# Expert results scattered to node order and loaded back in large transfers; seams of the dense stage rearranged

**Profile.** One profiled execution on the slowest core, in us unless ns is written; L12 is line 12 of the kernel. 1 busy time (PEld: TensorE's weight loads), 2 busy tenths in 40 slices (PEclk: granted clock), 3 DMA queues, 4 the chain that ended last, 5 costly groups with the idle time before them and its releaser, 6 DMA issues. The chain is left out here.

```text
span 794.4 us, 14881 instructions
## 1 busy us (share of the span) xinstructions
PE 679.0 (85%) x5665; PEld 593.7 (75%) x5666; DVE 597.5 (75%) x941; ACT 462.1 (58%) x758; POOL 204.8 (26%) x187
## 2 busy tenths in 40 slices
PE   3999949999999999999999997889734899999500
PEld 3777709999999999999999995667422688888400
DVE  6577987888899999999999997877679633344354
ACT  4654779988888888888898853555531111111000
POOL 1700001211223222322223310011232322232474
PEclk9799968999999999999999998999975899999855
DMA  9111014111101110110100049501123455555587
GB/s 319 66 54 53 1 46 141 56 54 54 54 29 54 54 54 28 54 55 28 64 2 2 2 159 338 198 9 45 54 81 107 123 162 163 170 166 158 172 285 243
DMA packets 37962, 78.57 MB, mean 99 GB/s; under 512 B 4592, under 2 KB 5872, under 8 KB 37872
## 3 DMA queue, kind: packets, MB, share of 16 engines
q1 hardware_dynamic: 32224, 59.15, 21.1%
q0 software_dynamic: 5680, 18.62, 9.1%
HBM read 59.14 MB, written 20.45 MB: 100 GB/s over the span
## 5 line engine op out<-in xcount | busy, mean ns | idle before, releaser
L819 ACT ACTIVATE sg<-p_s,d_bias 128x512 fp8e4<-128x512 f32 x512 | 298.9, 759 | 42.7 <-PE p_s L1080 42.7
L1189 PE MATMUL p_acc<-uv,sg 128*128 128x195 bf16 x2048 | 257.4, 248 | 2.8 <-DVE sg L878 2.8
L1195 PE MATMUL p_acc<-uv,m 128*128 128x195 bf16 x2048 | 257.3, 248 | 0.0
L1189 PEld LDWEIGHTS p_acc<-uv,sg 128*128 128x128 fp8e4 x2048 | 180.6, 98 | 7.6 <-DVE sg L878 3.7
L1195 PEld LDWEIGHTS p_acc<-uv,m 128*128 128x128 fp8e4 x2048 | 180.0, 97 | 0.4 <-DVE m L883 0.3
L741 POOL TENSOR_TENSOR sums<-sums,scale 128x520 f32<-128x520 f32 x32 | 45.0, 1407 | 337.8 <-DVE sums L894 337.8
L878 DVE SCALAR_TENSOR_TENSOR sg<-sg,adj 128x512 uint32<-128x512 uint32 x128 | 113.7, 888 | 7.1 <-ACT sg L819 6.9
L883 DVE TENSOR_TENSOR m<-sg,adj 128x512 uint32<-128x512 uint32 x128 | 103.2, 807 | 4.4
L1351 ACT ACTIVATE xt_hi<-p_t 128x512 fp32r<-128x512 f32 x39 | 23.3, 598 | 119.0 <-PE p_t L1493 119.0
L894 DVE TENSOR_REDUCE sums<-p_acc 128x130 f32<-128x390 f32 x128 | 69.5, 561 | 24.3 <-PE p_acc L1195 18.2
L1436 DVE TENSOR_TENSOR ring<-p_y,eb_bc 128x512 f32<-128x512 f32 x39 | 27.0, 692 | 73.6 <-PE p_y L1507 72.9
(11 more groups left out here) (244 smaller groups left out, 958.9 us busy)
## 6 DMA issues: line engine op xcount, KB each, us to landing
adj_in<-in_adj_t SPq DMA_DIRECT2D x32, 512.0 KB, 3.6
y_d<-ring SPq DMA_DIRECT2D x39, 256.0 KB, 3.3
ew_raw<-in_expert_w SPq DMA_DIRECT2D x8, 1024.0 KB, 12.8
x<-in_x SPq DMA_DIRECT2D x4, 1024.0 KB, 8.1
xn_d<-num SPq DMA_DIRECT2D x4, 1024.0 KB, 5.3
out_x<-x SPq DMA_DIRECT2D x16, 256.0 KB, 4.0
xs<-in_x SPq DMA_DIRECT2D x3, 1024.0 KB, 10.3
eb_bc<-in_expert_b SPq DMA_DIRECT2D x8, 256.0 KB, 4.8
```

The costliest lines, as they stand in the source:

```text
L819: act.activation(sg[:, half % RH, g % GH, j, :], p_s[:, n % 2, :], ACT.Sign, bias=d_bias[:, t, h:h + 1], saturate=False).then_inc(sign_don ...
L1189: pe.matmul(p_acc[:, i, DXX // 2:DXX], sg[:, ring, g, j, here], uv[:, first + j, h, 1].rearrange("p k d -> p (k d)"), start=(first + j == ...
L1195: mm = pe.matmul(p_acc[:, i, 0:DXX // 2], m1[:, ring, g, j, here], uv[:, first + j, h, 0].rearrange("p k d -> p (k d)"), start=False, stop ...
```

**Old kernel.**

| what | value |
|---|---|
| time, median of 3 runs (lowest to highest) | 797.49 us (796.22 to 797.88) |
| the profiled execution: its own time; its span | 796.25 us; 794.4 us |
| TensorE busy; VectorE; ScalarE; GpSimd | 679.0; 597.5; 462.1; 204.8 us |
| HBM read; written | 59.14 MB; 20.45 MB |
| one gather issue on GpSimd, mean (39 of node rows) | 1024 ns |
| 16 transposes of the last chunk's normalized rows (timeline, at 581.30) | 3.36 us |
| bias add of one expert tile (128x512), mean | 692 ns |
| one mixing step (128x512), mean in the last 60 us | 751 ns |

**Task.**

```python
# N=2048 nodes, 512 features, 8 heads of 64; float32
def layer(x, adj, ...):
    x = x + gnn(layernorm(x), adj)       # masked attention, then four dense layers
    x = x + ffn(layernorm(x)[None])[0]
    return x
...
# inside gnn, behind the attention
out = relu(enc @ W1.T + b1)              # 512 -> 256
out = relu(out @ W2.T + b2)              # 256 -> 128
out = relu(out @ W3.T + b3)              # 128 -> 256
out = out @ W4.T + b4                    # 256 -> 512
...
# ffn: 8 experts of 512x512, the best 2 of each node
scores = maximum(x @ gate_W + gate_b, 1e-4)
p = softmax(scores)
_, topk_idx = top_k(p, 2)
w = maximum(p, 0.1)
w = w / sum of w over the 2 chosen
comb = where(chosen, w, 0)
y = einsum('bsd,edf->bsef', x, expert_W) + expert_b
out = einsum('bsef,bse->bsf', y, comb) / 2
```

**Change tried.** Weight cuts of the dense layers move from the end of the attention into its last steps, and the reductions of the last head are waited for one at a time. The cut of the first experts' low parts goes from VectorE to GpSimd, that of the high parts to an earlier place on ScalarE. The choice of experts runs per chunk (`choice`), and the gate's bias is added by ScalarE while it copies. Transposes of a chunk go by node tile, each behind its own norm. The routing finds two numbers per slot: the node, and (by a second product per matmul for the later choice) the row of a table in node order, two halves of 2048 rows, into which GpSimd scatters each tile's results (`to`); unused rows go behind the table. SyncE loads the first half in four transfers of 1 MB as soon as the tiles of all experts but the last are out, the second half in eight of 512 KB when all used tiles are out; VectorE mixes all of the first half, then the second.

```diff
@@ -86,7 +86,7 @@
 xn2_d = nc.dram_tensor("xn2_d", (N, F), F32).ap()
-y_d = nc.dram_tensor("y_d", (NS * P, F), F32).ap()
+yn_d = nc.dram_tensor("yn_d", (TOPK * N + NS * P, F), F32).ap()
 adj_tiles = adj_t.rearrange("(t p) i -> p t i", p=P)
...
@@ -213,7 +213,11 @@
         ew_raw = sb(lent, "ew_raw", [P, E, KF, F])
+    with ExitStack() as lent:
+        back1 = sb(lent, "back1", [P, NT, F])
     ew_lo = sb(lay, "ew_lo", [P, E, KF, F], F32R)
+    with ExitStack() as lent:
+        back0 = sb(lent, "back0", [P, NT, F])
     with ExitStack() as lent:
...
@@ -753,9 +755,8 @@
             for c in range(NC):
-                if c == NC - 1:
-                    pool.wait_ge(y_cut, 5 * NC)
-                    early_lo(3)
+                pool.wait_ge(y_cut, 5 * (c + 1))
+                early_lo(c)
                 pool.wait_ge(mean_s, TC * (c + 1))
...
@@ -796,12 +797,21 @@
                 act.wait_ge(y_cut, (c + 1) * 5 + 3 if c + 1 < NC else NC * 5)
-                act.activation(g_rows, p_m[0:E, 3, :], ACT.Copy).then_inc(gr_out, 1)
+                if c == 0:
+                    act.wait_ge(small_in, 48)
+                act.activation(g_rows, p_m[0:E, 3, :], ACT.Identity, bias=gb_col).then_inc(gr_out, 1)
 
...
                                ACT.Copy).then_inc(g_out, 1)
+
+            def weight_hi(*names):
+                for name in names:
+                    act.wait_ge(*raw_in[name])
+                    if name == "w4":
+                        act.wait_ge(b4_s, 5)
+                    act.activation(cut[name][0][:], raw[name][:], ACT.Copy).then_inc(raw_hi, 1)
 
...
@@ -845,6 +852,10 @@
                     exp_last(2)
+                if c < NC:
+                    if c == 1:
+                        act.wait_ge(enc_s, NT)
+                    early_hi(c)
                 if c:
...
@@ -996,9 +1003,12 @@
 
-            def early_lo(e):
-                dve.wait_ge(ewhi_a_s, e + 1)
-                dve.tensor_tensor(ew_lo[:, e], ew_raw[:, e], ew_hi[:, e].bitcast(F32), ALU.subtract).then_inc(ewlo_a_s, 1)
+            def choice(c):
+                dve.wait_ge(small_in, 48)
+                dve.wait_ge(g_out, c + 1)
+                for n, ins in enumerate(choose(dve, slice(c * TC, (c + 1) * TC), choice_gt, choice_eq)):
+                    ins.then_inc(choice_s, 1)
+                    dve.wait_ge(choice_s, CHOICE * c + n + 1)
 
...
@@ -1027,8 +1036,10 @@
                     divide(earlier, e_sb[:])
-                if n in (HEADS - 5, HEADS - 3):
-                    bias_parts((n - HEADS + 5) // 2)
+                if n in (HEADS - H, HEADS - H + 1):
+                    bias_parts(n - HEADS + H)
+                if n >= HEADS - 5 and n < HEADS - 2:
+                    weight_lo(*cut_at[n - HEADS + 5])
 
...
@@ -1048,6 +1059,8 @@
                     hidden_lo(c, 2, 0)
+                if 2 <= c < NC:
+                    choice(c - 2)
                 if c == 0:
...
@@ -1060,15 +1073,8 @@
                     layer_out(c)
-                if 1 <= c < NC:
-                    early_lo(c - 1)
-            tiles = slice(0, NT - TC)
-            dve.wait_ge(small_in, 48)
-            dve.wait_ge(g_out, NC - 1)
-            dve.wait_ge(mm_done, LAYERS * NC)
-            for n, ins in enumerate(choose(dve, tiles, choice_tmp[:, 0, :], choice_tmp[:, 1, :])):
-                ins.then_inc(choice_s, 1)
-                dve.wait_ge(choice_s, n + 1)
+            choice(NC - 2)
+            choice(NC - 1)
 
...
@@ -1104,16 +1110,19 @@
                     pe.wait_ge(raw_lo, len(layers))
-                    pe.wait_ge(acc_read, TC * HEADS)
                 if c:
...
                 for o in range(F1 // P):
+                    if c == 0:
+                        pe.wait_ge(acc_read, TC * (HEADS - 1) + o + 1)
                     product(p_m[:, o, :], "w1", o, KF, et_hi, et_lo,
...
                     pe.wait_ge(x2_s, c * TC)
+                else:
+                    pe.wait_ge(acc_read, TC * HEADS)
                 product(p_m[:, 2, :], "w2", 0, 2, y_hi, y_lo,
...
@@ -1143,13 +1152,14 @@
             def turn_norm(c):
-                pe.wait_ge(xn2_s, (c + 1) * TC)
                 if c + 1 < NC:
                     pe.wait_ge(e_lo, (c + 2) * KF)
-                for f in range(KF):
-                    for i in range(TC):
+                for i in range(TC):
+                    pe.wait_ge(xn2_s, c * TC + i + 1)
+                    for f in range(KF):
                         mm = pe.transpose(p_t[:, f, i * P:(i + 1) * P], spare(c)[:, i, f * P:(f + 1) * P], id_sb[:])
-                    mm.then_inc(turned2, 1)
+                        if i == TC - 1:
+                            mm.then_inc(turned2, 1)
 
...
@@ -1175,7 +1185,7 @@
                     ring = half % RH
-                    if n == HEADS - 1 and at == NHALF - 1:
+                    if n == HEADS - 1 and at == NHALF - 2:
                         turn_enc(0)
...
@@ -1301,14 +1312,22 @@
 
-            def body(s, k, r, last):
-                sp.wait_ge(y_s, s + 1 + XR)
-                sp.dma_start(y_d.rearrange("(s p) f -> s p f", p=P)[bass.ds(s, 1)].rearrange("a p f -> p (a f)"),
-                             y_ring[:, r, :]).then_inc(y_out[r], 16)
-
-            slot_tiles(sp, body)
+            by_tile = yn_d[0:TOPK * N, :].rearrange("(a t p) f -> a p t f", a=TOPK, p=P)
+            sp.wait_ge(sc_step, AT_STORES)
+            early, full = ([sp.value_load(stores[0:1, i, r:r + 1], min_val=16, max_val=16 * (NS // XR))
+                            for r in range(XR)] for i in range(2))
+            for r in range(XR):
+                sp.wait_ge(y_out[r], early[r])
+                sp.sem_inc(carried, 1)
+            for i in range(NT // G0):
+                sp.dma_start(back0[:, i * G0:(i + 1) * G0, :], by_tile[0][:, i * G0:(i + 1) * G0, :]).then_inc(back0_in[i], 16)
+            for r in range(XR):
+                sp.wait_ge(y_out[r], full[r])
+                sp.sem_inc(carried, 1)
+            for i in range(NT // G1):
+                sp.dma_start(back1[:, i * G1:(i + 1) * G1, :], by_tile[1][:, i * G1:(i + 1) * G1, :]).then_inc(back1_in[i], 16)
             for t in range(NT):
-                sp.wait_ge(mixed, 2 * t + 2)
+                sp.wait_ge(mixed, NT + t + 1)
                 sp.dma_start(out_tiles[:, t, :], x2[:, t, :]).then_inc(out_s, 16)
...
@@ -1316,26 +1335,27 @@
             pool.wait_ge(ids_done, 1)
-            for s in range(NS):
+            def gather(s):
                 if s >= XR:
...
 
-            pool.wait_ge(sc_step, AT_STORES)
-            full = [pool.value_load(stores[0:1, r:r + 1], min_val=16 * (TOPK * NT // XR + 1), max_val=16 * (NS // XR + 1))
-                    for r in range(XR)]
-            for r in range(XR):
-                pool.wait_ge(y_out[r], full[r])
-                pool.sem_inc(carried, 1)
-            pool.wait_ge(turned3, NS)
-            for i in range(2 * NT):
-                if i == XR:
-                    pool.wait_ge(y_s, NS + XR)
-                if i >= GB:
-                    pool.wait_ge(mixed, i - GB + 1)
-                pool.indirect_dma_start(back(i), None, y_d,
-                                        bass.IndirectOffsetOnAxis(ap=pos_u[:, i % 2, i // 2:i // 2 + 1], axis=0)).then_inc(back_in[i % GB], 16)
+            def scatter(s):
+
+                pool.wait_ge(y_s, s + 1 + XR)
+                pool.indirect_dma_start(yn_d, bass.IndirectOffsetOnAxis(ap=to[:, s:s + 1], axis=0),
+                                        y_ring[:, s % XR, :], None).then_inc(y_out[s % XR], 16)
+
+            for s in range(XR):
+                gather(s)
+            pool.wait_ge(sc_step, AT_TO)
+            for s in range(NS):
+                if s + XR < NS:
+                    gather(s + XR)
+                if s:
+                    scatter(s - 1)
+            scatter(NS - 1)
 
...
@@ -1413,12 +1428,19 @@
             dve.wait_ge(node_done, 1)
-            dve.tensor_copy(ids[:], p_r[:, 256:256 + NS]).then_inc(ids_done, 1)
+            dve.tensor_scalar(ids[:], node_any, -1.0, 0.0, ALU.add, ALU.max).then_inc(ids_done, 1)
             step(dve.tensor_tensor(cmp_s, base[:].unsqueeze(1).broadcast_to([P, NS, E]), bound[:, 0:NS].unsqueeze(2).broadcast_to([P, NS, E]), ALU.is_le))
...
             assert steps[0] == AT_SLOT
+            step(dve.tensor_scalar(outside, bound[:, 0:NS], own_p1, float(TOPK * N), ALU.add, ALU.add))
+            step(dve.tensor_scalar(later, node_later, 0.0, float(N), ALU.is_gt, ALU.mult))
+            step(dve.tensor_scalar(missing, node_any, 0.0, None, ALU.is_equal))
+            step(dve.tensor_tensor(missing, missing, outside, ALU.mult))
+            step(dve.scalar_tensor_tensor(later, node_any, -1.0, later, ALU.add, ALU.add))
+            step(dve.scalar_tensor_tensor(to[:], missing, 1.0, later, ALU.mult, ALU.add))
+            assert steps[0] == AT_TO
             for e in range(EARLY, E):
...
@@ -1431,7 +1453,8 @@
                 dve.wait_ge(y_done, s + 1)
```

(98 more changed lines are left out.)

**After the run.** Faster: a run takes 3.9% less time than it did.

The changed kernel takes 766.22 us (median of 4 runs, 765.74 to 768.17) against 797.68 us before: a ratio of 0.9609, 95% interval 0.9583 to 0.9635.

What follows compares the result with a forecast made beforehand. The prediction took the end to be bound by transfers returning expert rows; 13 us there, 1.6 us net at the seams and about 3 us from VectorE's lighter chunk loop made 18 us: 779 us expected, between 768 and 789.

Steps and rivals of the forecast that it cites:

- the way back of the expert rows: Behind the expert loop: loading first choices early and scattering results ends the kernel near 781 instead of 794.4, gaining 13 us.
- the seams: From attention to layer 1 and through the routing: net gain 1.6 us, plus about 3 us from VectorE's lighter chunk loop.
- The rate behind the loop: After the last expert's results: the remaining 10.6 MB pass at 300 GB/s in 35 us.
- What the early load hides: About five tiles of 3.2 us before the loop's end: 120 GB/s free, so some 2 MB come hidden.
- GpSimd's two issues per tile: In the expert loop: two GpSimd issues of 1.0 us per tile fit in 3.2 us.
- delayed gathers: Expert loop rival: scatters and early loads delay gathers, TensorE waits 0.6 us in 39 tiles (23 us): 802 us; slower 0.04.
- Layer 1 behind the attention: At the attention's end: layer 1 starts behind the first of four reductions, not all four, gaining 2.3 us.
- The chunk loop: Per-chunk attention-to-routing work: about 3 us from VectorE's lighter loop, 1.3 us from last-chunk transposes, only four following the norm.
- The choice: Last chunk's choice of experts: its steps, 3 us in all, move out of the serial chain into a gap.
- The sixteen extra products: In the routing: sixteen more matmuls of 0.21 us cost 3.3 us.
- The six extra steps: In the routing: six more VectorE steps cost 1.7 us.

**Why the prediction was wrong in size.**

The direction was right. Of the measured 31.5 us about 20 are gained on the way back of the expert rows, where 13 were forecast, and about 10.4 at the seams, where the terms came to 4.6. The main cause of the 20 us, and of 7 of the 13.5 us by which the forecast fell short, is what limited the end of the kernel before: not the transfer engines, as the prediction said, but GpSimd, which issued 32 gathers of 256 KB one by one, 1.25 us and more apart, 42.6 us in all from 743.72 to 786.34. The row from which the prediction took the transfer share of 0.88 also has GpSimd busy for 7.87 of 10 us. With half the bytes in each gather the time fell by only 3.1 us while the transfer share fell from 0.88 to 0.64; with the 32 gathers replaced by plain loads of the same size that ScalarE issued, it fell by 10.3 us. The Trainium skill, "DMA: Bandwidth & Descriptors", section "SWDGE vs HWDGE vs iDMA", says that descriptors of transfers issued by GpSimd are made by software on its cores, and those of SyncE and ScalarE by hardware; by that rule the limit leaves with the issuing engine and not with the bytes, and the two runs agree.

- **The rate behind the loop.** The prediction sized what remains at 10.6 MB and 300 GB/s, 35 us, with a rate taken from stretches that GpSimd's issue had limited. Plain transfers move 387 to 407 GB/s there. This is the step that failed: the changed kernel spends 26.8 us from the first load of the second half (737.43) to the end (764.2), where the forecast had 35. The bytes were nearly right: 366 GB/s on the mean of this stretch, its tail with it, make 9.8 MB.
- **What the early load hides.** About 2 MB was forecast, from five tiles (16 us) at 120 GB/s. Until 735 the transfers move, by estimate, about 1.9 MB above what the gathers and scatters need: 0.4 MB from 725 to 730 (238 GB/s) and 1.5 MB from 730 to 735 (411 GB/s). The size was right, the way was not: the load went out at 724.36, only 10.4 us before the last product, and most of it came when the gathers had ended. It counts: with the first half loaded only when all results are out the kernel took 772.9 us, 6.7 us more. It also has a price: from the last used bias add (729.60) to the load of the second half it takes 7.8 us, where the prediction had 6.0 and the first gather of the kernel before followed after 3.8 (739.97 to 743.72). With the first half held back it is 5.9 us (728.57 to 734.50), so about 1.9 us are the scatter landing behind the early load, and the rest is the scatter itself, as forecast.
- **The steps together.** Seams 10.4 us (786.2 with them alone); scatter and plain loads without the early load 13.2 us (772.9); the early load 6.7 us (766.2). Large transfers are no rung: with 32 loads of one tile in place of twelve larger ones the kernel took 765.4 us.
- **GpSimd's two issues per tile.** The prediction held that they fit into a tile's 3.2 us, and named delayed gathers as the way to a slower kernel. The expert loop takes 121.1 us against 121.0: nothing was delayed.
- **Layer 1 behind the attention.** Forecast 2.3 us for starting behind the first reduction; the first product moves by 2.24 us (479.17 to 476.93). It now follows the attention's last products at once, which themselves come 0.9 us later than before (476.65 for 475.78), so the match in size is partly luck. The clock makes more of it and takes it back. The stretch view of both kernels, before and then after (third column from the right is the granted clock):

```profile
479.00:486.00 7.00, 6.83 (x18) 5.40 (x19) 4.55 (x12) 1.96 (x4) 1.79 (x4) 0.56 0.98 350
```

```profile
477.00:483.00 6.00, 5.66 (x26) 4.33 (x24) 3.78 (x10) 0.68 (x2) 1.79 (x4) 1.00 0.87 285
483.00:489.00 6.00, 3.02 (x7) 1.73 (x7) 4.65 (x9) 3.68 (x7) 0.00 (x0) 0.71 0.91 329
489.00:496.00 7.00, 6.30 (x23) 5.07 (x24) 5.57 (x11) 6.22 (x10) 0.00 (x0) 0.51 1.04 393
```

  Before, TensorE had waited 2.89 us and ran layer 1 near the lower of its two levels (0.56 of 2.4 GHz); after, it doesn't wait, and layer 1 is done 5.1 us earlier. Then it waits 1.0 and 1.5 us for ScalarE, the clock falls to 0.51, and the second chunk begins only 1.9 us earlier (504.30 and 502.44).
- **The chunk loop.** About 4 us were forecast, of which 1.3 for the last transposes. From the second chunk to the last scores it is 8.3 us. With VectorE's cut of the low weight parts put back the kernel took 770.3 us, 4.1 us more, so about half is that cut: it stood before the norm of three of the four chunks and also slowed GpSimd's small step from 0.20 to 2.15 us, which the prediction had overlooked in the trace of before. The Trainium skill, "SBUF — State Buffer", section "SBUF: two separate sides", says that a VectorE operation with two SBUF inputs and a GpSimd operation that reads SBUF lock each other out for a whole instruction; this step, which ends with the cut beside it, agrees. The rest, about 3.7 us, is likely the transposes by tile: TensorE's waits before them add up to 12.6 us in the kernel before, 7.6 us with the cut put back and 3.7 us in the changed kernel; but no run undid them alone. In the last chunk they begin 0.60 us behind the norm's start and no longer 1.97 us, as forecast, but the gate's products then wait for ScalarE's copies, and of 1.3 us the last scores gain only 0.6 (8.36 us behind the norm's start, before 8.96).
- **The choice.** Forecast 3 us: from the last scores to the cast of the choices that the count of the rows reads (588.94 to 595.58, and 578.75 to 582.25) 6.6 us become 3.5 us. 1.0 us is given back at once: a routing step now waits for its constants until 584.17, a load that the choice had covered.
- **The sixteen extra products.** A cost of 3.3 us was forecast; the chain from the first to the numbers takes 7.54 us before and 7.57 us after. VectorE sets its pace with 32 steps, as the groups of the changed kernel show:

```profile
L1428 DVE TENSOR_SCALAR ring<-iota_h,rest_f,node_no 128x128 f16<-128x128 f16 x32 | 7.2, 306 | 0.0
...
L1511 PE MATMUL p_q<-ring 128*128 128x39 f16 x16 | 3.4, 214 | 0.0
```

  A product lasts 0.21 us but the next can begin inside it (two of them start 0.05 us apart in the timeline), so two fit into VectorE's 0.23 us. The six extra steps were right: 1.4 us measured, 1.7 forecast, and 0.5 us for three more that the prediction did not count, which set when the first half may be loaded.

In sum the seams gave 10.4 us where the prediction's terms came to 4.6 us: the chunk loop 4.0 us more than forecast, the costs 3.1 us less (1.9 for 5.0), layer 1 and the choice 0.4 and 0.9 us less. These parts are read from one execution of each kernel. The way back gave 20 us where it had 13 us.

**What to carry to other kernels.**

A transfer share of 0.88 doesn't prove that transfers are the limit: look also at the engine that issues them. Where its issues stand a fixed distance apart, with the same small gap whatever the releaser, number times distance is the time to compare with, and the bytes count for little (here 3.1 us for half of them); then make the irregular transfer while something else runs, and leave plain transfers for the end. Take a rate for the new stretch from stretches that the new limit governs, not from the one that is to be removed.

**What the runs showed of the hardware that was not expected.**

Plain loads and stores together kept 387 to 407 GB/s for 25 us on one core, with transfers of 256 KB as well as of 1 MB. A GpSimd step of 0.20 us on a 128x4 tile took 2.15 us beside a 2.26 us VectorE subtraction of two 128x2048 operands, while a 4.60 us subtraction of the same size on GpSimd (at 561.30 in the changed kernel) beside VectorE's statistics, which read one operand, left those at their 0.69 us.
